# Two warming passes of TensorE behind the column passes taken out, half a pass put in ahead of them

**Profile.** The page is one execution under the profiler, slowest core; times in us unless marked ns, Lnnn a source line. Parts: engine busy times, 40 slices in busy tenths (PEclk is TensorE's granted clock), DMA queues, the critical chain, the costliest instruction groups (busy, mean ns, idle before and its releaser), DMA issues.

```text
span 107.6 us, 1896 instructions; the slowest of 8 cores (105.2 to 107.6 us)
## 1 busy us (share of the span) xinstructions
PE 97.5 (91%) x642; PEld 83.0 (77%) x642; DVE 72.0 (67%) x269; ACT 68.3 (64%) x192; POOL 26.9 (25%) x56
## 2 busy tenths in 40 slices
PE   5799999999999999999999999999679999999700
PEld 2299965989996348789999998999679989688500
DVE  3376687898863454466575757556889667988970
ACT  3126999626592298578669697887588261676580
POOL 6481810991000005200000000000263405050460
PEclk9999999999999999999999999999999999999985
DMA  1999992000000000000000000000000000000005
GB/s 36 239 244 279 336 299 111 9 3 0 0 0 6 3 0 0 0 0 0 0 0 6 0 0 0 0 0 6 3 0 0 0 0 0 0 9 0 0 0 195
DMA packets 2174, 4.80 MB, mean 45 GB/s; under 512 B 498, under 2 KB 884, under 8 KB 2164
## 3 DMA queue, kind: packets, MB, share of 16 engines
q1 hardware_dynamic: 2016, 4.67, 14.7%
q10 hardware_dynamic: 148, 0.01, 0.1%
HBM read 4.15 MB, written 0.52 MB: 43 GB/s over the span
## 4 chain that ended last, share of the span: by engine, by line
PE 78%; DVE 10%; ACT 5%; DMA 3%; issue 1%; ACTq 0%; DVEq 0%
PE ps L688 31%; PE ps L457 4%; PE ps L614 3%; PE ps L484 3%; DMA ends_i<-ends 3%; ACT gate_t L1040 2%; DVE stats L1271 2%; PE ps L623 2%; DVE r L1455 2%; PE ps L647 2%; PE ps L514 2%; PE ps L524 2%; PE ps L665 2%; PE ps L812 2%; PE ps L830 2%; PE ps L822 2%
## 5 line engine op out<-in xcount | busy, mean ns | idle before, releaser
L1040 ACT ACTIVATE gate_t<-ps,gate_bias 128x128 f32<-128x128 f32 (+3 forms) x72 | 25.7, 423 | 6.6 <-PE ps L688 6.4
L688 PE MATMUL ps<-hid,lw 128*128 128x128 f32 (+2 forms) x96 | 15.6, 309 | 0.1
L688 PEld LDWEIGHTS ps<-hid,lw 128*128 128x128 f32 x96 | 13.4, 190 | 1.2 <-DVE hid L1351 0.5
L688 PE MATMUL ps<-h_all,lw 128*128 128x256 f32 (+1 forms) x40 | 11.7, 443 | 0.0
L688 PEld LDWEIGHTS ps<-h_all,lw 128*128 128x128 f32 x40 | 7.5, 190 | 3.5 <-issue 2.6
L1049 ACT ACTIVATE tanh_c<-gate_t 128x128 f32<-128x128 f32 (+2 forms) x18 | 6.2, 344 | 5.6 <-DVE gate_t L1341 4.8
L419 POOL TENSOR_TENSOR rstd<-var_eps,mhalf 128x4 f32<-128x4 f32 x1 | 1.2, 1206 | 31.4 <-DVE var_eps L1392 31.4
L1008 ACT ACTIVATE log_var<-moments,ln_eps 128x2 f32<-128x2 f32 x14 | 4.1, 294 | 6.6 <-DVE moments L1277 6.3
L688 PE MATMUL ps<-h_quads,lw 128*128 128x128 f32 x60 | 8.0, 278 | 0.1
L688 PEld LDWEIGHTS ps<-h_quads,lw 128*128 128x128 f32 x60 | 7.3, 192 | 0.4 <-DVE h_quads L1351 0.4
L1331 DVE SCALAR_TENSOR_TENSOR input_gated<-gate_t 128x128 f32<-128x128 f32 (+2 forms) x12 | 3.9, 327 | 4.9 <-ACT gate_t L1040 4.8
(11 more groups left out here) (228 smaller groups left out, 242.3 us busy)
## 6 DMA issues: line engine op xcount, KB each, us to landing
lw<-lstm_w SPq DMA_DIRECT2D x3, 512.0 KB, 10.9
wl<-late SPq DMA_DIRECT2D x1, 704.0 KB, 9.6
x<-xn SPq DMA_DIRECT2D x1, 512.0 KB, 6.9
out<-o_s SPq DMA_DIRECT2D x2, 256.0 KB, 2.1
xT<-first SPq DMA_DIRECT2D x1, 320.0 KB, 3.8
xT<-xt SPq DMA_DIRECT2D x1, 256.0 KB, 3.9
lw<-lstm_w SPq DMA_DIRECT2D x1, 256.0 KB, 7.1
we<-early SPq DMA_DIRECT2D x1, 192.0 KB, 4.8
```

The source lines that it names most:

```text
L688: m = mm(gate_at(k, g, q), lw[:, mat, q, :], h, start=opens and opens_bank(k, q), stop=True, skip_group_check=True)
L1040: m = activation(gate_out(k, g, q), gate_at(k, g, q), ACT.Tanh, scale=0.5 if p == 1 else 0.25, bias=gate_bias[:, p - 1, q:q + 1])
```

**Starting point.**

| | before |
|---|---|
| time, median of 3 (lowest to highest) | 109.31 us (109.0 to 109.4) |
| time of the profiled execution | 109.31 us |
| its span, slowest core (core 1) | 107.6 us |
| spans of cores 0 to 7 | 105.2, 107.6, 106.0, 105.8, 105.8, 105.9, 106.9, 106.5 us |
| TensorE busy, core 1 | 97.5 us (91%) |
| VectorE, ScalarE, GpSimd busy | 72.0, 68.3, 26.9 us |
| chain that ended last | TensorE 78%, VectorE 10%, ScalarE 5%, DMA 3% |

**Task.**

```python
Xq = (H @ W_lin.T).reshape(bt, n, h, dh)          # the queries
Xv = (H @ W_val.T).reshape(bt, n, h, dh)
Qs, Kt = Xq[:, src], Xq[:, dst]
e = jnp.einsum('behd,hd->beh', leaky_relu(Qs + Kt, 0.2), a)
e = e + jnp.log(A0[src, dst] + 1e-8)[None, :, None]
# softmax over the edges of one source, then the sum of attn * Xv[dst] per source, then @ W_out.T
```

**Modification.** The constant becomes one number. Ahead of the column passes stand five warming passes, as before, and now one more over half of the columns (256 of 512). The two warming passes behind the column passes are taken out, so that the wait for `xT0` and the queries follow the column passes directly in TensorE's program.

```diff
-WARM_UP = (5, 2)
+WARM_UP = 5
...
             pe.wait_ge(S["warm_ok"], 1)
-            keep_warm(WARM_UP[0], bank(1, 3))
+            keep_warm(WARM_UP, bank(1, 3))
+            mm(bank(1, 3)[:, 0:HALF], warm[:], per_group_row(warm[:])[:, 0:2, :], start=True, stop=True)
             pe.wait_ge(S["parts_ok"], 1)
             for c in range(EC):
                 mm(ps[:, 6, E + 4 * c:E + 4 * c + 3], parts[:, c * P:(c + 1) * P], weigh[:, P - 1:P + 2], start=True,
                    stop=True)
             mm(ps[:, 6, 0:E], weigh[:, 0:P], parts[:], start=True, stop=True).then_inc(S["cols_mm"], 1)
-            keep_warm(WARM_UP[1], bank(1, 3))
```

**Outcome.** The kernel now needs 0.73% more time.

| | before | with the change |
|---|---|---|
| time, median of 20 executions each | 108.60 us | 109.46 us |
| ratio to before, 95% interval | | 1.0073 (1.0053 to 1.0092) |
| profiled execution: time, span of the slowest core | 109.31, 107.6 us | 109.86, 108.1 us |
| spans of cores 0 to 7 in it | 105.2, 107.6, 106.0, 105.8, 105.8, 105.9, 106.9, 106.5 us | 107.0, 106.0, 106.9, 106.8, 107.1, 107.5, 108.1, 108.1 us |
| slowest of the 8 cores, median over executions | 106.9 us (23) | 107.75 us (20) |

The kernel became slower by 0.7%.

A forecast was written before the change was run, and what follows sets the result against it. TensorE in program order was taken as the bound; on core 1 a 0.8 us earlier query start less 0.5 us of slow running left 0.3 to 0.4 us gain, from 109.31 to 109.0 us, range 108.4 to 109.9.

The forecast's parts named there:

- TensorE's order bounds this stretch: From the queries to the sorting products, TensorE's program order sets the time; some 98.6 us follow on cores 0 and 1.
- The queries run at two paces: Query records run at 1.2 GHz until about 8.9 us on core 1, 7.5 on core 6; queries took 1.83 to 3.40 us.
- The slowest core's queries begin at 4.7 us instead of 5.49: Core 1's queries start where xT lands and end near 7.9 us; 0.8 - 0.5 leaves 0.3 to 0.4 us gain.
- The pace still changes when it did: On core 1 TensorE still speeds up at 8.9 us, so the last 1.0 us runs slow; core 1 likeliest stays slowest.
- The strongest way to slower: TensorE idling 0.5 us for xT on core 6 delays its faster pace; loses 1.7 us, wins 0.25; over 0.5% slower: 0.28.
- The predicted time, 109.0 us: Whole kernel: likeliest time with core 1 still slowest and keeping its small gain, between 108.4 and 109.9 us.

**Why the prediction was wrong.**

The main cause of the loss: without the two warming passes no matmul runs behind the column passes, on six of eight cores for 0.2 to 0.3 us until the input xT lands and on all through the first weight load of the queries (the products of xT that come next), and TensorE stays at 1.2 GHz longer. In the profiled execution all 16 query records ran slow on seven of eight cores (3.71 to 3.78 us), where before it was one of eight. The shift that the earlier start gives is smaller. With the two passes replaced by an idle wait of about their length, so that the queries began 0.1 us later in the median, the kernel took 1.013 times as long as before, and with the half pass kept and a single pass put back behind the columns 0.998 times (0.9950 to 1.0007), against 1.0073 for the change. So the passes on the critical path pay for themselves.

Point by point:

- *TensorE's order bounds this stretch, and a shift there reaches the end in full.* Right. From the first edge-feature product on, 97.3 to 97.9 us remain on every core of both kernels. The permutation and the one-hot tiles were ready at 6.26 us on the slowest core after, the sorting products began at 8.13.
- *The queries run at two paces and the moment of the change differs by core.* Right, and decisive. The records of 256 columns took 0.213 us at 1.2 GHz and 0.11 us at 2.4 GHz, while the granted clock read 1.00 throughout.
- *The slowest core's queries begin at 4.7 us instead of 5.49 and keep a gain of 0.3 to 0.4 us.* This term was too large. The late start at 5.49 us came from an edge list that landed only at 3.64 us on that core; on the other seven the queries began at 4.77 to 5.00 us, and in none of the five other profiled executions did a core begin its column passes as late as there (4.08 us; the latest elsewhere was 3.76). And two starts were set side by side that the trace counts differently: 5.49 us is the end of the pass ahead, 4.7 us would be the start of the first weight load, which is exposed then. Counted alike, all-slow queries take 3.78 us from there instead of 3.40, 0.38 us more (0.17 us for the load, 0.21 us for the counting). By this estimate that core starts at 4.7 + 0.38 = 5.08 instead of 5.49 us and keeps 0.2 us; core 6 starts at 4.34 + 0.38 = 4.72 instead of 4.93 us, 0.2 us earlier, of which half is left if the pace changes when it did.
- *The pace still changes when it did, and the core that was slowest in the profile stays the slowest.* This is the step that failed: the delay of the change of pace by the idle time stood at nothing in the sum. The first edge-feature product, behind the queries and the sorting products, started at a median of 9.56 us over the eight cores instead of 8.25, and the core that had been slowest became the fastest (106.0 us). The metric is the worst of eight draws of the moment at which the pace changes, taken anew in each execution. One late core in one profile was read as the rule, and a loss of over 0.5% got a chance of only 0.28. The slowest core went from 106.9 to 107.75 us in the median, and spans of 107.2 us or more from 7 of 184 core spans to 53 of 160.
- *The strongest way to slower: the idle time while xT lands puts off the change of pace on core 6 from 7.5 to 10.9 us, span 108.4, time 110.1 us.* This is what happened, in kind and, in that execution, nearly in size, after an idle wait of 0.32 us and not the 0.5 us that was read: core 6 changed near 10 us, its span was 108.1 and that execution took 109.86 us. That the same core came out slowest is luck (core 7 spanned 108.1 us too); over 20 executions the loss is 0.86 us.
- *The predicted time, 109.0 us, was counted from 109.31.* The median of before over 20 executions is 108.60, so the forecast of 0.3 us faster has to be set beside the measured 0.86 us slower. That the measured 109.46 us lies within the forecast 108.4 to 109.9 is owed to the high start and says nothing for the reasoning.

The half pass ahead did what could be hoped of it, which is little: alone it measured 0.9997 (0.9972 to 1.0021), with column passes that start at 3.57 to 3.63 us on every core. What it was meant for is an idle stretch ahead of the column passes, as the slowest core of before had it (0.65 us; its pace changed last, near 8.9 us). With it alone none of 80 core spans reached 107.2 us, against 7 of 184 before: a hint that it helps there, but too few to call it shown.

In the profiled execution of the changed kernel two cores had the same rows up to the queries, to 0.01 us, and no recorded wait; one changed pace near 6.9 us, the other near 7.9 us. The Trainium skill, in the page "TensorE: Matmul & The Clock Gate", section "Part 1: The HAM clock gate", says that the low rate is the default, that activity releases it, and that the monitor runs free of the kernel's start, so that the moment varies from run to run. The traces agree, with this scatter between two like cores.

Not settled: the wait for xT and the exposed weight load weren't taken apart. The two cores of the changed kernel with no recorded wait, only the exposed load, ran 12 and all 16 of their query records slow, where with the half pass added and both passes kept it was 4 to 7 on every core; that is a hint that the load alone can do it. Nor is it shown whether the idle stretch counts or the matmuls that are missing: every kernel that lost had both. The second half of xT can land late as well: with both passes taken out and nothing added, one core of the profiled execution waited 1.17 us for it between the two groups of queries. How often this happens isn't known. Nor was it tried whether narrower passes than 512 columns would hold the pace as well.

**What to carry to other kernels.**

A filler pass on the critical path isn't waste as long as TensorE is still at its low rate: taking it out saves its length at most, and an idle stretch in its place costs the difference of the two rates for as long as it puts off the change of pace. Fill the seam just up to the landing of the next input, with the first weight load still under the filler: here one pass (0.54 us) did as well as two. And where the time is that of the slowest of many cores, read every core of the profile as a draw: a change that makes long spans more frequent costs time even where some core gains.

**What the runs showed of the hardware that was not expected.**

An idle stretch of TensorE of 0.3 us (for xT) plus an exposed weight load, behind 3 us of nearly unbroken matmuls, went with a change of pace that came 2.5 us later (near 10 us instead of 7.5 on the same core in the two profiled executions).

The granted clock in the trace read 1.00 while records of 256 columns took 0.213 us, the pace of 1.2 GHz.

An exposed float32 weight load of 128x128 at the low rate added 0.16 to 0.17 us to the queries (first record 582 ns instead of 421; all 16 slow records 3.78 us instead of 3.61 in the timeline), where under a running pass it added none.
